# Cross attention: the normalisation and the masked high copies of q on ScalarE, x filled by a transfer within SBUF

## The chip, the core and the metric

The kernel runs on one core of a Trainium2 chip. The core has five engines that run side by side and wait for each other by semaphores: TensorE (matrix products), VectorE, ScalarE, GpSimd, and SyncE, which here only issues transfers. SBUF is the working memory of 128 partitions; PSUM takes TensorE's results. The metric is the time of one execution on the device in microseconds (us); less is better.

## What is computed

A decoder of two layers on x, 32 batches of 128 tokens of width 256. Each of the six steps ends with a residual and a normalisation of each token's row. The change lies in the cross attention, which stands once in each layer (16 heads of width 16, keys and values from a context of the same size):

```python
x = _layernorm(x + _L0_attn_ref(x, ...))
x = _layernorm(x + _L0_xattn_ref(x, ctx_1024, ctx_1024, ...))   # layer 0
x = _layernorm(x + _L0_ffn_ref(x, ...))
x = _layernorm(x + _L1_attn_ref(x, ...))
x = _layernorm(x + _L1_xattn_ref(x, ctx_1024, ctx_1024, ...))   # layer 1
x = _layernorm(x + _L1_ffn_ref(x, ...))

def _layernorm(x, axis=-1, eps=1e-05):
    m = jnp.mean(x, axis=axis, keepdims=True)
    v = jnp.var(x, axis=axis, keepdims=True)
    return (x - m) / jnp.sqrt(v + eps)
...
q = split_heads(query @ Wq.T + bq)
k = split_heads(key @ Wk.T + bk)
v = split_heads(value @ Wv.T + bv)
scores = jnp.einsum('bhqd,bhkd->bhqk', q, k) / np.sqrt(HEAD_DIM).astype(np.float32)
attn = jax.nn.softmax(scores, axis=-1)
ctx = jnp.einsum('bhqk,bhkd->bhqd', attn, v)
...
return ctx @ Wo.T + bo
```

## The kernel before

The function `cross_attention` is called twice, as stage L0x and stage L1x. Each call goes through 16 pairs of batches (`NP = 16`, 256 tokens each). Every engine has its program written out by hand: a function `step(p, ...)` says what it does for pair p, in this order and no other, and `over_pairs_deep` runs it for p = 0 to 15 (steps 2 to 13 as a loop of two). An engine does its instructions one after the other; a wait of one holds all behind it.

Values are kept as two half-precision parts, high and low (`hi`, `lo`), so that a product is three matrix products. A pair's scores are made in four blocks n = 0 to 3 (two halves of the heads, two batches). For each block TensorE writes first scores into A in two halves of four heads (L1049), VectorE takes their maxima (L949, `neg_max`) and A is free again; TensorE also makes the full scores S (L291), subtracts the maxima (L1064), and ScalarE takes two exponentials, one in full and one in half precision (L900, L901). The low part of these (`probc_lo`, L818) is made by VectorE for blocks 0 and 2 and by GpSimd for 1 and 3. TensorE multiplies by the values into O.

For the next pair, p+1, the same step projects q, k and v into one PSUM tile, MP. ScalarE makes q's high part (L884), VectorE its low part (L956). To keep heads apart, each part is copied four times, each time with the rows of other heads multiplied by zero (`mask_heads`, L282): the high copies `q_heads_hi` by VectorE, the low ones by GpSimd. A semaphore `heads_high` tells TensorE that the four are there.

For earlier pairs the step finishes what was begun. The output projection and the residual r of pair p-1 come at the end of step p (L138), with VectorE's moments (L144, L147); GpSimd then makes `rstd`, the inverse root of variance plus eps (L153, L156). The normalised rows `xn` of pair p-2 are made in step p by VectorE (`tail_apply`, two instructions, L165), TensorE transposes them (L184) into MT, ScalarE copies xn into x (L177) and the transposed tile's high part into xT (L191), and VectorE makes its low part (L196).

The orders that matter here, for step p:

- VectorE: maximum of block 0 (two halves), xn of p-2, low part of q of p+1, four high copies, maximum of block 1, then normalisation by the sums, `probc_lo` of block 0, and on to blocks 2 and 3.
- ScalarE: q's high part of p+1, exponentials of block 0, copy of x and high part of xT for p-2, exponentials of block 1, k's high part, and so on.
- TensorE: A and S of block 0, q projection of p+1, maxima of block 0, values of block 3 of p-1, transposes of xn of p-2, first half of A of block 1, S of block 1, k projection of p+1, second half of A, maxima of block 1, and on.
- GpSimd: `probc_lo` of block 1, low copies of q, `rstd` of p-1, `probc_lo` of block 3, bias on x, low part of v, low part of the context (`cc_lo`).
- SyncE: the load of the context of pair p+2.

Of the kernel before, what the change touches and what calls it, by code (L numbers as in the profile page):

```python
# [8 lines left out]
ALU = mybir.AluOpType  # L9
# [3 lines left out]
P = 128  # L13
# [25 lines left out]
def after(eng, sem, count):  # L39

    if isinstance(count, int) and count <= 0:
        return
    eng.wait_ge(sem, count)
# [28 lines left out]
def pair_tiles(p):  # L72
    return bass.ds(p * 2, 2)
# [37 lines left out]
class Tail:  # L111
# [4 lines left out]
    def __init__(self, sem, sb):  # L116
        self.r = sb("r", [P, 2, D])
        self.stats = sb("stats", [P, 2, 6])
        self.moments = sb("moments", [P, 2, 2])
        self.vare = sb("vare", [P, 2])  # L120
        self.rstd = sb("rstd", [P, 2])
        self.xn = sb("xn", [P, 2, D])
        self.y_done = sem("y_done")
        self.r_done = sem("r_done")
        self.moments_done = sem("moments_done")
        self.vare_done = sem("vare_done")
        self.rstd_done = sem("rstd_done")
        self.xn_done = sem("xn_done")
        self.x_stored = sem("x_stored")
        self.xT_done = sem("xT_done")  # L130
        self.xT_high = sem("xT_high")
        self.xT_low = sem("xT_low")
# [17 lines left out]
def tail_rstd(pool, mem, tl, p):  # L150

    after(pool, tl.moments_done, 2 * p + 2)
    pool.tensor_tensor(tl.vare[:], tl.moments[:, :, 1], mem.eps, ALU.add)\  # L153
        .then_inc(tl.vare_done, 1)
    after(pool, tl.vare_done, p + 1)
    pool.tensor_tensor(tl.rstd[:], tl.vare[:], mem.neg_half, ALU.pow).then_inc(tl.rstd_done, 1)  # L156


def tail_apply(dve, tl, p, r, xn_used):
# [589 lines left out]
def cross_attention(nc, mem, tag, ctxT_in, wq, wk, wv, wo, bq, bk, bv, bo):  # L749
# [4 lines left out]
    with ExitStack() as ctx:  # L754
# [40 lines left out]
        @block.sync  # L795
        def _(sp):
            def load(p, k, u):
                after(sp, ct_low, p - 1)
                sp.dma_start(ct[u][:], ctxT_in[:, :, pair_tokens(p)]).then_inc(ct_loaded[u], 16)

            def step(p, k, u, before, more):
                if more >= 2:
                    load(p + 2, k + 1, u)

            for dst, src in ((b_q, bq), (b_k, bk), (b_v, bv.to_broadcast([P, D])), (b_o, bo.to_broadcast([P, D]))):
                sp.dma_start(dst[:], src).then_inc(bias_loaded, 16)
            w.load(sp, WQ, wq)
            w.load(sp, WK, wk)
            load(0, 0, 0)
            w.load(sp, WV, wv)  # L810
            w.load(sp, WO, wo)
            load(1, 0, 1)
            over_pairs_deep(sp, step)

        def prob_lo(eng, p, n, done):

# [5 lines left out]
        def _(pool):  # L822
# [17 lines left out]
            def step(p, k, u, before, more):  # L840
                if more:
                    after(pool, q_low, 2 * p + 4)
                prob_lo(pool, p, 1, low_odd)
                if more:
                    split_q(p + 1, 1 - u)
                if before:
                    tail_rstd(pool, mem, tl, p - 1)
                prob_lo(pool, p, 3, low_odd)
                if more:
                    after(pool, tl.r_done, p)  # L850
                    add_bias(p + 1, 1 - u)
                    v_lo(p + 1, 1 - u)
                if more >= 2:
                    ct_lo(p + 2, u)
# [13 lines left out]
            pool.wait_ge(bias_loaded, 16 * 4)  # L868
            add_bias(0, 0)
            over_pairs_deep(pool, step)  # L870
            tail_rstd(pool, mem, tl, NP - 1)

        @block.scalar
        def _(act):
# [4 lines left out]

            def q_hi(p):  # L880
                after(act, q_done, p + 1)
                after(act, heads_high, p)
                for m in range(DB):
                    act.activation(q_cut.hi[:, m, :], MP[:, m, :], ACT.Identity, bias=b_q[:, m:m + 1])\  # L884
                        .then_inc(q_high, 1)

            def k_hi(p, u):
                after(act, k_done, p + 1)
# [19 lines left out]
            def step(p, k, u, before, more):  # L908
                if more:
                    q_hi(p + 1)  # L910
                exp(p, 0)
                if before >= 2:
                    tail_copy_x(act, mem, tl, p - 2)
                    tail_xT_high(act, mem, tl, p - 2, MT[:])
                exp(p, 1)
                if more:
                    k_hi(p + 1, 1 - u)
                if before:
                    ctxT_hi(p - 1)
                exp(p, 2)  # L920
                exp(p, 3)
                if more:
                    v_hi(p + 1, 1 - u)
                if more >= 2:
                    ct_hi(p + 2, k + 1, u)
# [3 lines left out]
            ct_hi(0, 0, 0)  # L929
            act.wait_ge(bias_loaded, 16 * 4)  # L930
            q_hi(0)
            w.high(act, WV)
            k_hi(0, 0)
            v_hi(0, 0)
            w.high(act, WO)
            ct_hi(1, 0, 1)
            over_pairs_deep(act, step)
            tail_copy_x(act, mem, tl, NP - 2)
            tail_xT_high(act, mem, tl, NP - 2, MT[:])
            ctxT_hi(NP - 1)  # L940
            tail_copy_x(act, mem, tl, NP - 1)
            tail_xT_high(act, mem, tl, NP - 1, MT[:])

        @block.vector
        def _(dve):
# [6 lines left out]
            def split_q(p, u):  # L952
                after(dve, q_high, 2 * p + 2)
                after(dve, heads_low, p)
                for m in range(DB):
                    dve.scalar_tensor_tensor(q_cut.lo[:, m, :], MP[:, m, :], b_q[:, m:m + 1], q_cut.hi[:, m, :],  # L956
                                             ALU.add, ALU.subtract).then_inc(q_low, 1)
                mask_heads(dve, mem.half_mask, q_heads[u].hi, q_cut.hi, heads_high)

            def k_lo(p, u):  # L960
                after(dve, k_high, 2 * p + 2)
# [22 lines left out]

            def residual(p, u):
                after(dve, xb_ready, p + 1)
                tail_residual(dve, tl, p, MT[:], xb[u][:])
                tail_stats(dve, tl, p, tl.r)

            def step(p, k, u, before, more):  # L990
                maximum(p, 0)
                if before >= 2:
                    tail_apply(dve, tl, p - 2, tl.r, tl.x_stored)
                if more:
                    split_q(p + 1, 1 - u)
                maximum(p, 1)
# [20 lines left out]
            k_lo(0, 0)  # L1017
            add_bv(0)
            over_pairs_deep(dve, step)
            tail_apply(dve, tl, NP - 2, tl.r, tl.x_stored)  # L1020
            normalize(NP - 1, 1)
            tail_xT_low(dve, mem, tl, NP - 2, MT[:])
            ctxT_lo(NP - 1)
            residual(NP - 1, 1)
            tail_apply(dve, tl, NP - 1, tl.r, tl.x_stored)
            tail_xT_low(dve, mem, tl, NP - 1, MT[:])

        @block.tensor
        def _(pe):
# [12 lines left out]

            def first_scores(p, n, u, a):
                blk, tok = n % 2, slice((n // 2) * P, (n // 2 + 1) * P)
                after(pe, heads_high, p + 1)
                after(pe, k_high, 2 * p + 2)
                after(pe, max_done, 2 * (4 * p + n) + a)
                for s in range(4):
                    last = pe.matmul(A[:, s, :], q_heads[u].hi[ROWS[a], s, blk, tok], k_T[u].hi[ROWS[a], blk, tok],  # L1049
                                     start=True, stop=True)  # L1050
                last.then_inc(a_done, 1)
# [1338 lines left out]
```

## Time and profile before

| what | value |
|---|---|
| median of 3 runs | 2850.75 us (2847.87 to 2858.95) |
| the profiled execution | 2849.2 us, its span 2847.4 us |
| busy in the span: TensorE, VectorE, ScalarE, GpSimd | 2052.5, 1840.6, 1129.9, 1298.8 us |
| stage L0x (542 to 915 us of the span) | 373 us |
| stage L1x (2123 to 2492 us) | 369 us |

The busy time of an engine is the sum over all stages. What a change is worth in one stage is read from the order of the instructions there: which engine waits, for how long, and for whom. The profile names the instruction that ended a wait. TensorE's granted clock is a share of 2.4 GHz; it has two levels, 2.4 and 1.2 GHz, and a mean between 0.5 and 1.0 says how the stretch was divided between them.

### The profile page before, as it was taken

What the parts mean: (1) busy time and instruction counts of PE and PEld (TensorE: products, weight loads), DVE (VectorE), ACT (ScalarE), POOL (GpSimd) and SP (SyncE); (2) the same over time, 40 slices, a digit from 0 to 9 for tenths busy, and PEclk for the clock granted to TensorE, in tenths of its full rate; (3) what the DMA queues carried; (4) which work ended last, traced back from release to release, by engine and by line L of the source; (5) the groups of instructions that cost most, each with busy time, mean ns of one, the idle gap of its engine ahead of it and who ended that gap; (6) DMA issues with size and microseconds to landing.
All of it is one profiled execution on the core that took longest, in us unless ns stands there. A gap on an engine that the chain in (4) does not pass through costs nothing. (4 is left out here: it accounts for less than half of the span.)

```text
span 2847.4 us, 60714 instructions
## 1 busy us (share of the span) xinstructions
PE 2052.5 (72%) x21300; PEld 1652.6 (58%) x21301; DVE 1840.6 (65%) x3208; ACT 1129.9 (40%) x1880; POOL 1298.8 (46%) x1140
## 2 busy tenths in 40 slices
PE   5666666487877127999999999947757788711585
PEld 3444444365655016999999999936635666511474
DVE  6999998478886794434444434356647888756554
ACT  2333323255554213444444444434425555420343
POOL 4555454345443643545454545432124554450464
PEclk7677677689997558999999999968979999855798
DMA  2000000100000642333232323230010000051120
GB/s 65 16 22 15 15 22 8 34 13 11 14 8 1 207 149 39 49 50 48 49 49 49 50 48 50 43 72 12 0 33 13 12 11 11 1 177 61 54 70 26
DMA packets 94501, 119.35 MB, mean 42 GB/s; under 512 B 10620, under 2 KB 82943, under 8 KB 94400
## 3 DMA queue, kind: packets, MB, share of 16 engines
q0 software_dynamic: 31680, 48.25, 9.6%
q1 hardware_dynamic: 53920, 60.55, 6.8%
q10 hardware_dynamic: 8800, 9.18, 1.0%
q8 instruction: 66, 1.08, 0.2%
q14 instruction: 35, 0.29, 0.0%
HBM read 77.56 MB, written 42.21 MB: 42 GB/s over the span
## 5 line engine op out<-in xcount | busy, mean ns | idle before, releaser
L1673 POOL DMA_INDIRECT x_kept<-L_y,L_token x142 | 251.1, 1769 | 353.7 <-DVE L_gate L1788 234.5
L1782 DVE TENSOR_TENSOR L_hT_lo<-L_h,L_hT_hi 128x512 f16<-128x512 f32 x330 | 228.6, 693 | 227.1 <-ACT L_hT_hi L1748 227.1
L219 PE MATMUL L_YB<-L_down_hi,L_hT_hi 128*128 x1320 | 360.7, 273 | 15.3 <-DVE L_r L1807 14.1
L219 PE MATMUL L_HB<-L_xT_hi,L_up_hi 128*128 128x256 f16 x1320 | 361.6, 274 | 11.4 <-DVE L_xT_lo L1776 11.4
L220 PE MATMUL L_HB<-L_xT_lo,L_up_hi 128*128 128x256 f16 x1320 | 361.4, 274 | 0.0
L221 PE MATMUL L_HB<-L_xT_hi,L_up_lo 128*128 128x256 f16 x1320 | 361.2, 274 | 0.0
L220 PE MATMUL L_YB<-L_down_lo,L_hT_hi 128*128 x1320 | 360.5, 273 | 0.0
L221 PE MATMUL L_YB<-L_down_hi,L_hT_lo 128*128 x1320 | 360.5, 273 | 0.0
L1643 POOL DMA_INDIRECT L_rows<-gated_rows,L_token x188 | 188.1, 1001 | 189.5 <-SPq L1581 133.0
L1738 ACT ACTIVATE L_xT_hi<-L_XB 128x512 f16<-128x512 f32 x94 | 56.4, 600 | 471.9 <-PE L_XB L1692 323.2
L1747 ACT ACTIVATE L_h<-L_HB 128x512 f32<-128x512 f32 x330 | 196.5, 596 | 99.3 <-PE L_HB L221 90.0
L1827 DVE TENSOR_SCALAR L_y<-L_YB,L_gate 128x256 f32<-128x256 f32 x142 | 62.2, 480 | 250.7 <-PE L_YB L221 244.9
L1748 ACT ACTIVATE L_hT_hi<-L_HB 128x512 f16<-128x512 f32 x330 | 195.1, 591 | 0.0
L409 POOL TENSOR_TENSOR ga_attc_lo<-ga_att,ga_attc_hi 128x1024 f16<-128x1024 f32 x64 | 136.7, 2136 | 71.4 <-ACT ga_attc_hi L472 71.4
L219 PEld LDWEIGHTS L_YB<-L_down_hi,L_hT_hi 128*128 128x128 f16 x1320 | 129.4, 98 | 36.2 <-issue 21.2
L578 DVE TENSOR_TENSOR_SCAN ga_decay<-ga_GB,ga_diagonals 128x1024 f32<-128x1024 f32 x64 | 146.2, 2285 | 6.4 <-PE ga_GB L661 2.4
L219 PEld LDWEIGHTS L_HB<-L_xT_hi,L_up_hi 128*128 x1320 | 129.6, 98 | 30.8 <-issue 16.1
L221 PEld LDWEIGHTS L_HB<-L_xT_hi,L_up_lo 128*128 x1320 | 129.7, 98 | 15.6
L220 PEld LDWEIGHTS L_HB<-L_xT_lo,L_up_hi 128*128 x1320 | 129.7, 98 | 15.2
L220 PEld LDWEIGHTS L_YB<-L_down_lo,L_hT_hi 128*128 128x128 f16 x1320 | 129.3, 98 | 15.2 <-issue 0.2
L221 PEld LDWEIGHTS L_YB<-L_down_hi,L_hT_lo 128*128 128x128 f16 x1320 | 129.4, 98 | 14.9
L949 DVE TENSOR_REDUCE L0x_neg_max<-L0x_A 128x4 f16<-128x512 f32 x128 | 87.9, 686 | 48.3 <-PE L0x_A L1049 46.6
(450 smaller groups left out, 6405.7 us busy)
## 6 DMA issues: line engine op xcount, KB each, us to landing
gated_rows<-L_x ACTq DMA_DIRECT2D x2, 4224.0 KB, 17.0
x_kept<-L_x SPq DMA_DIRECT2D x2, 4096.0 KB, 14.6
r_raw<-in_L_ffn_up_w SPq DMA_DIRECT2D x16, 512.0 KB, 4.2
r_raw<-in_L_ffn_down_w SPq DMA_DIRECT2D x16, 512.0 KB, 4.4
r_raw<-in_L_ffn_W SPq DMA_DIRECT2D x16, 512.0 KB, 4.0
ga_xt<-in_xT SPq DMA_DIRECT2D x16, 256.0 KB, 2.9
ga_xb<-in_x SPq DMA_DIRECT2D x16, 256.0 KB, 2.8
L0x_ct<-in_ctxT SPq DMA_DIRECT2D x16, 256.0 KB, 2.7
```

Of the source, the lines that this page charges most:

```text
L219: pe.matmul(out, s_hi, m_hi, start=start, stop=False)
L220: pe.matmul(out, s_hi, m_lo, start=False, stop=False)
L221: return pe.matmul(out, s_lo, m_hi, start=False, stop=stop)
L409: pool.tensor_tensor(att_cut[n % 2].lo[:], att[n % 2][:], att_cut[n % 2].hi[:], ALU.subtract)\
L578: dve.tensor_tensor_scan(decay[n % 2][:].rearrange("p h t -> p (h t)"), GB[:].rearrange("p h t -> p (h t)"), diagonals[:].rearrange("p h t ...
L949: dve.tensor_reduce(neg_max[n % 2][:, 4 * a:4 * a + 4], A[:], AX.X, ALU.max, negate=True)\
L1643: pool.indirect_dma_start(rows[u][:, t, :], None, gated_rows, token(s, t)).then_inc(rows_loaded[u], 16)
L1673: pool.indirect_dma_start(x_rows, token(s, t), y[s % RING][:, t, :], None, compute_op=ALU.add).then_inc(added, 16)
L1747: act.activation(h32[g % 2][:], bank[:], gelu)
L1748: act.activation(hT[u % 2].hi[:, 2 * g:2 * g + 2, :], bank[:], gelu).then_inc(h_high, 1)
L1782: dve.tensor_tensor(hT[u % 2].lo[:, 2 * g:2 * g + 2, :], h32[g % 2][:], high, ALU.subtract)\
L1827: done = dve.tensor_scalar(y[u][:, t, :], YB[:, t, 0:D], gate[u][:, t, :], None, ALU.mult)
```

## The change

Three pieces of work change hands, in both cross-attention stages and there only.

1. xn is made by ScalarE (`tail_apply_act`) instead of VectorE, as r times `rstd` plus a shift. GpSimd makes the shift, minus the mean times `rstd`, with two more small operations around `rstd` (`tail_shift`).
2. The four high copies of q are made by ScalarE, two behind the exponentials of block 0 and two behind those of block 2; `heads_high` now counts copies, four for each pair.
3. x is filled from xn by a transfer that SyncE issues (`tail_send_x`), instead of ScalarE's copy; the next xn waits until it has landed.

```diff
+def tail_shift(pool, mem, tl, p):
+    after(pool, tl.moments_done, 2 * p + 2)
+    pool.tensor_tensor(tl.minus_mean[:], mem.zeros32[:, 0:2], tl.moments[:, :, 0], ALU.subtract)
+    tail_rstd(pool, mem, tl, p)
+    after(pool, tl.rstd_done, p + 1)
+    pool.tensor_tensor(tl.shift[:], tl.minus_mean[:], tl.rstd[:], ALU.mult).then_inc(tl.shift_done, 1)
+
+def tail_apply_act(act, tl, p):
+    after(act, tl.shift_done, p + 1)
+    after(act, tl.x_stored, 16 * p)
+    after(act, tl.xT_done, p)
+    for j in range(2):
+        act.activation(tl.xn[:, j, :], tl.r[:, j, :], ACT.Identity, bias=tl.shift[:, j:j + 1],
+                       scale=tl.rstd[:, j:j + 1]).then_inc(tl.xn_done, 1)
+
+def tail_send_x(sp, mem, tl, p):
+    after(sp, tl.xn_done, 2 * p + 2)
+    sp.dma_start(mem.x[:, pair_tiles(p), 0:D], tl.xn[:]).then_inc(tl.x_stored, 16)
...
         def _(sp):
             def step(p, k, u, before, more):
                 if more >= 2:
                     load(p + 2, k + 1, u)
+                if before >= 2:
+                    tail_send_x(sp, mem, tl, p - 2)
...
         def _(pool):
                 if before:
-                    tail_rstd(pool, mem, tl, p - 1)
+                    tail_shift(pool, mem, tl, p - 1)
                 prob_lo(pool, p, 3, low_odd)
...
         def _(act):
+            def split_q(p, u, heads):
+                after(act, q_high, 2 * p + 2)
+                for h in heads:
+                    act.activation(q_heads[u].hi[:, h, :, :], q_cut.hi[:], ACT.Copy,
+                                   scale=mem.half_mask[:, h:h + 1]).then_inc(heads_high, 1)
...
                 if more:
                     q_hi(p + 1)
                 exp(p, 0)
+                if more:
+                    split_q(p + 1, 1 - u, (0, 1))
                 if before >= 2:
-                    tail_copy_x(act, mem, tl, p - 2)
+                    tail_apply_act(act, tl, p - 2)
                     tail_xT_high(act, mem, tl, p - 2, MT[:])
                 exp(p, 1)
...
                 exp(p, 2)
+                if more:
+                    split_q(p + 1, 1 - u, (2, 3))
                 exp(p, 3)
...
         def _(dve):
             def split_q(p, u):
...
-                mask_heads(dve, mem.half_mask, q_heads[u].hi, q_cut.hi, heads_high)
...
             def step(p, k, u, before, more):
                 maximum(p, 0)
-                if before >= 2:
-                    tail_apply(dve, tl, p - 2, tl.r, tl.x_stored)
                 if more:
                     split_q(p + 1, 1 - u)
                 maximum(p, 1)
...
         def _(pe):
-                after(pe, heads_high, p + 1)
+                after(pe, heads_high, HG * (p + 1))
```

ScalarE, from the start of a step in the loop of stage L0x. In these lists `L_x` is x, `L_xT_hi` the high part of xT, `const` the masks; ISA and REGISTER_ALU rows are the engine's own waits and counting. Before:

```order
L884 ACTIVATE L0x_q_hi<-L0x_MP,L0x_bq 128x256 x2
L43 ISA
L900 ACTIVATE L0x_prob<-L0x_S 128x1024
L901 ACTIVATE L0x_probc_hi<-L0x_S 128x1024
L43 ISA
L177 ISA
L177 ACTIVATE L_x<-L0x_xn 128x2x256
L43 REGISTER_ALU
L191 ISA
L191 ACTIVATE L_xT_hi<-L0x_MT 128x2x256
```

And now:

```order
L915 ACTIVATE L0x_q_hi<-L0x_MP,L0x_bq 128x256 x2
L43 ISA
L937 ACTIVATE L0x_prob<-L0x_S 128x1024
L938 ACTIVATE L0x_probc_hi<-L0x_S 128x1024
L43 REGISTER_ALU
L921 ACTIVATE L0x_q_heads_hi<-L0x_q_hi,const 128x512 x2
L43 REGISTER_ALU x2
L174 ACTIVATE L0x_xn<-L0x_r,L0x_shift,L0x_rstd 128x256 x2
L216 ISA
L216 ACTIVATE L_xT_hi<-L0x_MT 128x2x256
```

Two masked copies and the two instructions of xn stand between the exponentials of block 0 and the high part of xT, where the copy of x stood.

VectorE in the same step, from the second half of the maximum of block 0 to the maximum of block 1. Before:

```order
L949 TENSOR_REDUCE L0x_neg_max<-L0x_A 128x4
L43 REGISTER_ALU
L43 ISA
L165 TENSOR_SCALAR L0x_xn<-L0x_r,L0x_moments,L0x_rstd 128x256 x2
L43 ISA
L956 SCALAR_TENSOR_TENSOR L0x_q_lo<-L0x_MP,L0x_bq,L0x_q_hi 128x256 x2
L282 TENSOR_SCALAR L0x_q_heads_hi<-L0x_q_hi,const 128x512 x4
L43 ISA
L949 TENSOR_REDUCE L0x_neg_max<-L0x_A 128x4
```

And now:

```order
L991 TENSOR_REDUCE L0x_neg_max<-L0x_A 128x4
L43 ISA
L998 SCALAR_TENSOR_TENSOR L0x_q_lo<-L0x_MP,L0x_bq,L0x_q_hi 128x256 x2
L43 ISA
L991 TENSOR_REDUCE L0x_neg_max<-L0x_A 128x4
```

Of what stood between the two maxima only the low part of q is left. TensorE's order is the same before and after.

## Rows read from the trace of the kernel before

**Rows 1.** Busy time by stretch, both stages: stretch, length, each engine, clock, transfers.
```profile
542.00:915.00 373.00, 293.62 (x3805) 219.56 (x3803) 289.90 (x499) 187.32 (x267) 179.99 (x173) 0.88 0.03 10
2123.00:2492.00 369.00, 287.16 (x3804) 215.33 (x3802) 289.43 (x499) 187.22 (x267) 179.73 (x173) 0.90 0.03 10
```

**Rows 2.** Timeline, VectorE, one pair: start, duration (us), line, operation, tiles, [idle before].
```profile
707.29 0.69 DVE L949 TENSOR_REDUCE L0x_neg_max<-L0x_A 128x4 f16<-128x512 f32 x1 [0.49 <-PE L0x_A L1049]
707.90 2.89 DVE L165 TENSOR_SCALAR L0x_xn<-L0x_r,L0x_moments,L0x_rstd 128x256 f32<-128x256 f32 x2
...
711.50 2.10 DVE L282 TENSOR_SCALAR L0x_q_heads_hi<-L0x_q_hi,const 128x512 f16<-128x512 f16 x4
...
714.91 0.69 DVE L949 TENSOR_REDUCE L0x_neg_max<-L0x_A 128x4 f16<-128x512 f32 x1 [0.71 <-PE L0x_A L1049]
```

**Rows 3.** Timeline, VectorE, the pair after that one.
```profile
731.06 0.69 DVE L949 TENSOR_REDUCE L0x_neg_max<-L0x_A 128x4 f16<-128x512 f32 x1 [0.49 <-PE L0x_A L1049]
...
738.25 0.69 DVE L949 TENSOR_REDUCE L0x_neg_max<-L0x_A 128x4 f16<-128x512 f32 x1 [0.70 <-PE L0x_A L1049]
```

**Rows 4.** Timeline, TensorE, the same stretch as rows 2.
```profile
709.41 0.18 PE L219 MATMUL L0x_O<-L0x_v_hi,L0x_probc_hi 128*128 128x17 f16 x1 [0.29 <-POOL L0x_probc_lo L818]
...
710.85 0.65 PE L184 MATMUL L0x_MT<-const,L0x_xn 128*128 128x128 f32 x4 [0.67 <-DVE L0x_xn L165]
711.43 0.28 PE L1049 MATMUL L0x_A<-L0x_kT_hi,L0x_q_heads_hi 64*128 64x128 f16 x2
...
713.07 0.28 PE L219 MATMUL L0x_MP<-L0x_cc_hi,L0x_w_hi 128*128 128x256 f16 x1 [0.59 <-POOL L0x_cc_lo L830]
...
714.48 0.39 PE L1049 MATMUL L0x_A<-L0x_kT_hi,L0x_q_heads_hi 64*128 64x128 f16 x4
```

**Rows 5.** Timeline, ScalarE, the same stretch.
```profile
708.71 0.84 ACT L884 ACTIVATE L0x_q_hi<-L0x_MP,L0x_bq 128x256 f16<-128x256 f32 x2 [0.95 <-PE L0x_MP L221]
...
711.25 0.65 ACT L177 ACTIVATE L_x<-L0x_xn 128x512 f32 x1
```

**Rows 6.** Timeline, ScalarE, two copies back to back ahead of it.
```profile
706.61 0.63 ACT L895 ACTIVATE L0x_v_hi<-L0x_v 128x512 f16<-128x512 f32 x1
707.13 0.63 ACT L878 ACTIVATE L0x_cc_hi<-L0x_ct 128x512 f16<-128x512 f32 x1
```

**Rows 7.** Groups by line, shapes apart, ScalarE: count, busy us, mean ns, idle before.
```profile
L884 ACT ACTIVATE L0x_q_hi<-L0x_MP,L0x_bq 128x256 f16<-128x256 f32 x32 | 13.4, 470 | 24.2 <-PE L0x_MP L221 24.2
...
L2042 ACT ACTIVATE wa_probT_hi<-wa_PB 128x256 f16<-128x256 f32 x16 | 6.1, 384 | 9.4 <-PE wa_PB L2181 9.4
```

**Rows 8.** Timeline, ScalarE, in the last layer (L1753).
```profile
2677.73 1.09 ACT L1753 ACTIVATE L_y<-L_r,L_shift,L_rstd 128x256 f32<-128x256 f32 x2 [2.75 <-DVE L_shift L1820]
```

**Rows 9.** Timeline, GpSimd, the same stretch as rows 2.
```profile
706.29 0.20 POOL L153 TENSOR_TENSOR L0x_vare<-L0x_moments,const 128x2 f32<-128x2 f32 x1 [5.18 <-DVE L0x_moments L147]
706.57 0.70 POOL L156 TENSOR_TENSOR L0x_rstd<-L0x_vare,const 128x2 f32<-128x2 f32 x1
707.23 2.13 POOL L818 TENSOR_TENSOR L0x_probc_lo<-L0x_prob,L0x_probc_hi 128x1024 f16<-128x1024 f32 x1
```

**Rows 10.** Timeline, ScalarE, ahead of block 3's exponential.
```profile
728.13 1.02 ACT L900 ACTIVATE L0x_prob<-L0x_S 128x1024 f32<-128x1024 f32 x1 [4.39 <-PE L0x_S L1064]
```

**Rows 11.** The page's transfers by line: count, KB each, median us to landing.
```profile
L0x_ct<-in_ctxT SPq DMA_DIRECT2D x16, 256.0 KB, 2.7
```

**Rows 12.** Busy time by stretch, two pairs.
```profile
707.99:731.75 23.76, 19.21 (x243) 14.41 (x241) 18.86 (x33) 11.86 (x17) 11.78 (x12) 0.86 0.04 11
731.75:752.98 21.23, 16.79 (x243) 12.78 (x241) 18.18 (x34) 11.74 (x17) 10.96 (x12) 1.00 0.04 12
```

**Rows 13.** Timeline, VectorE, second pair of the first stage.
```profile
582.79 0.69 DVE L949 TENSOR_REDUCE L0x_neg_max<-L0x_A 128x4 f16<-128x512 f32 x1 [2.36 <-PE L0x_A L1049]
```

**Rows 14.** Busy time by stretch, the time between that pair's two maxima of block 1.
```profile
580.43:583.48 3.05, 2.32 (x13) 1.24 (x11) 0.69 (x2) 0.00 (x0) 0.00 (x0) 0.50 0.28 86
```

**Rows 15.** Line L165 alone, first stage: count, duration ns min/median/max, first and last start.
```profile
L165 DVE TENSOR_SCALAR L0x_xn<-L0x_r,L0x_moments,L0x_rstd x32: 401/1360/2198, 598.0 to 922.7; 128x256 f32<-128x256 f32 x32
```

More of the change, by code:

```diff
@@ L128, in __init__ @@
         self.xn_done = sem("xn_done")
+        self.minus_mean, self.shift, self.shift_done = sb("minus_mean", [P, 2]), sb("shift", [P, 2]), sem("shift_done")
         self.x_stored = sem("x_stored")
@@ L813, in _ @@
             over_pairs_deep(sp, step)
+            tail_send_x(sp, mem, tl, NP - 2)
+            tail_send_x(sp, mem, tl, NP - 1)
+            sp.wait_ge(tl.x_stored, 16 * NP)
         def prob_lo(eng, p, n, done):
@@ L870, in _ @@
             over_pairs_deep(pool, step)
-            tail_rstd(pool, mem, tl, NP - 1)
+            tail_shift(pool, mem, tl, NP - 1)
         @block.scalar
@@ L881, in q_hi @@
                 after(act, q_done, p + 1)
-                after(act, heads_high, p)
+                after(act, heads_high, HG * p)
+                after(act, q_low, 2 * p)
                 for m in range(DB):
@@ L931, in _ @@
             q_hi(0)
+            split_q(0, 0, range(HG))
             w.high(act, WV)
@@ L937, in _ @@
             over_pairs_deep(act, step)
-            tail_copy_x(act, mem, tl, NP - 2)
+            tail_apply_act(act, tl, NP - 2)
             tail_xT_high(act, mem, tl, NP - 2, MT[:])
             ctxT_hi(NP - 1)
-            tail_copy_x(act, mem, tl, NP - 1)
+            tail_apply_act(act, tl, NP - 1)
             tail_xT_high(act, mem, tl, NP - 1, MT[:])
@@ L986, in residual @@
                 after(dve, xb_ready, p + 1)
+                after(dve, tl.xn_done, 2 * p)
                 tail_residual(dve, tl, p, MT[:], xb[u][:])
@@ L1019, in _ @@
             over_pairs_deep(dve, step)
-            tail_apply(dve, tl, NP - 2, tl.r, tl.x_stored)
             normalize(NP - 1, 1)
@@ L1024, in _ @@
             residual(NP - 1, 1)
-            tail_apply(dve, tl, NP - 1, tl.r, tl.x_stored)
             tail_xT_low(dve, mem, tl, NP - 1, MT[:])
```

## The prediction

> **What bounds the kernel now.** I read the totals first, then one pair of sequences on each engine. The change touches only the two cross-attention stages, 373 and 369 us of the span; VectorE is busy for 290 us of the first and 289 of the second, ScalarE for 187 of each [rows 1]. So VectorE is the fullest engine by a little, and ScalarE is half idle. The totals do not say who waits for whom, so I walk through one pair (p in the code) in order of time. I set t = 0 at 707.98, where VectorE ends its second maximum of block 0 (707.29 + 0.69) [rows 2]. From there to the end of the second maximum of block 1, 714.91 + 0.69 = 715.60, VectorE needs 7.62 us [rows 2]. The next pair needs 738.94 - 731.75 = 7.19 [rows 3]. The two kinds of pair alternate. In this stretch VectorE does the normalisation (2.89) and the four masked copies (2.10) [rows 2]; everything that the change moves lies here.
>
> TensorE's order in this stretch is what matters: values of the pair before, four transposes of the normalised rows xn, the first scores of block 1 (tile A), the full scores, the k projection, the second half of A. It waited 0.67 us for xn, started the transposes 0.06 after xn ended (707.90 + 2.89 = 710.79), and wrote A 0.58 later [rows 2, 4]. VectorE's next maximum reads A. So **xn stands on the way to the next maximum**, through TensorE's queue, on whichever engine it is computed.
>
> **The change, part by part.**
> VectorE loses 2.89 + 2.10 = 4.99 us in this pair; in others the normalisation is shorter, and I take 4.8 as the mean. What is late next is not VectorE: after the low part of q, its next instruction is the maximum of block 1, which needs A, which needs the transposes, which need xn.
>
> ScalarE now makes xn, behind q's high part, both exponentials of block 0 and two of the four masked copies. The first three stand as before: the instruction after the second exponential starts at 711.25, t = 3.27 [rows 5]. There the x copy stands now; a masked copy takes its place. No row shows a masked copy on ScalarE. The nearest is a copy of the same 128x512 from SBUF, 0.63 long, the next instruction starting 0.52 after it [rows 6]. The scale is now a column, one number for each partition; a 128x256 form with a bias column takes 470 ns, one without 384 [rows 7]. So 0.09 is added: a step of 0.61, two copies 1.22, and xn starts at t = 4.49. Its two instructions, with a scale and a bias column on 128x256, are the form that the last layer already runs, 1.09 for the two [rows 8]. xn ends at t = 5.58, where VectorE ended it at 710.79, t = 2.81.
>
> From there with TensorE's own steps: transposes at 5.64, A at 6.22 (+0.58), and VectorE reads A 0.43 after TensorE starts a group of four (714.48 to 714.91) [rows 2, 4]. The first maximum of block 1 therefore starts at 6.65. TensorE goes on with the full scores and the k projection. From A to the end of the scores the rows show at most 1.05 (711.43 to 713.07 less the wait of 0.59); their ends overlap what follows, so I take 0.75 as an estimate and keep 1.05 for the range. The projection and the way to the second A take 714.48 - 713.07 = 1.41 [rows 4]. So: 6.97, 8.38, VectorE at 8.81, end at 9.50. Against 7.62 and 7.19 that is 1.88 and 2.31 **later, 2.1 us in the mean**.
>
> GpSimd gets two small operations, on 128x2, before its low part of block 3. A like one starts 0.28 before its successor; so 0.56 more, and the low part ends at 707.23 + 2.13 + 0.56, t = 1.94 [rows 9]. TensorE's values wait for it (709.41 today [rows 4]), but end near t = 2.7, still 2.9 before xn. The k projection's input from GpSimd arrived at 713.07, t = 5.09 [rows 4]; with 0.56 more, 5.65, it is under the 6.97. Both are covered by the wait for xn.
>
> The other two masked copies, 1.22, stand between the exponentials of blocks 2 and 3, where ScalarE waits 4.39 for scores [rows 10]: nothing. Without that cover they would cost 1.22 a pair, 32 us in all.
>
> The transfer of x, 256 KB, runs beside everything; a load of that size lands in 2.7 us [rows 11], and the next xn, which must wait for it, is a whole pair (over 21 us [rows 12]) away. On SyncE's queue the load of the context for pair p+3 now stands behind the send of pair p-2, which waits for ScalarE at t = 5.58. That load is needed at the end of the next step, most of a pair later, so the 2.7 fits. If the transfer took over 21 us, each pair would grow by the excess.
>
> From the end of block 1 to the next t = 0, VectorE's and TensorE's orders are unchanged; there I expect only the shift.
>
> **TensorE's clock.** One pair at a granted clock of 1.00 (2.4 GHz) takes 21.23; the one before it takes 23.76 at 0.86 [rows 12], a part of it at 1.2 GHz. In that pair TensorE had waited 0.29, 0.67 and 0.59 in the stretch above [rows 4]. The wait for xn now grows from 0.67 to about 2.9, so more falls are to be expected, and some will reach the k projection. What that costs is seen in the second pair of the first stage: VectorE waited 2.36 for the second A at a clock of 0.50 [rows 13, 14] against 0.71 at full clock [rows 2], 1.65 more. Bounds: 0 (falls as frequent as now) to 1.65 in the first half plus about 1.2 more in the second (half of 23.76 - 21.23). I take 0.9, a little over half of the 1.65. The Trainium skill, TensorE: Matmul & The Clock Gate, section What's actually happening, says that the clock is throttled by default and that activity releases it; by that the longer wait pulls towards the upper bound.
>
> **The sum.** 13 pairs a stage (p = 2 to 14) have all of this, 26 in both: 26 x 2.1 = 55. The last pair of each stage has no masked copies, 2.1 - 1.2 = 0.9, so 2 in both. The first two pairs have no xn and win perhaps half of the 2.1 that the copies took, 4 in all; each end loses 0.56 on GpSimd [rows 9], 0.3 on ScalarE (1.09 against 2 x 0.40 [rows 8, 15]) and up to 1 for the last transfer, near 4 in both. These two cancel. Clock: 26 x 0.9 = 23. Together 80 on the profiled execution's 2849.2, 2929; the median of the runs is 1.5 above that execution, so **2930**.
>
> **A rule weighed.** On VectorE the two instructions of xn take 2.89, though one alone has been as short as 0.401 (median 1.36) [rows 2, 15]; on ScalarE the two take 1.09 [rows 8]. The Trainium skill, ScalarE: Activation LUTs, section Rules for kernel authors, sends adds and multiplies to VectorE, up to about three times faster. Read at its limit, 3 x 0.401 = 1.2 for each instruction would make 2.4 instead of 1.09, and the sum an estimated 34 us higher, 2964. The row is of the same form, so it decides and this case gets no chance: what hurts here is not the price on ScalarE but the place in its queue.
>
> **Rivals.**
> (a) VectorE's relief counts in full. For: it is the fullest engine, and nearly always busy in the stretch. The gain is 26 x 4.8 = 125, so 2726, faster. Against: it needs A at about t = 2.5, so xn at t = 1.5, before ScalarE has even finished the exponentials. Break-even is xn at 5.58 - 2.1 = 3.5; that could come only if the exponentials and copies ran much shorter than their rows. Chance 0.07.
> (b) Shift and recovery cancel: a later stretch of the pair wins the 2.1 us back, because an engine that lags today has caught up by then. Against: the order there is VectorE and TensorE in turn, with nothing taken away. About 2851. Chance 0.05.
> (c) Cheap copies, no more clock falls: copies and xn at the 0.42 that q's high part shows for one (0.84 for two [rows 5]) put xn at 3.27 + 4 x 0.42 = 4.95, a shift of 2.1 - 0.63 = 1.47 a pair: 38 + 2, so 2891. Chance 0.10.
> (d) Falls in nearly every pair, in both halves, and 1.05 for the scores: 2.4 + 1.65 + 1.2 = 5.2 a pair, 135 + 2, so 2988. Chance 0.18, taken from 2960 up.
> The forecast, between 2895 and 2960, has 0.60.
>
> **How the numbers follow.** The range goes from (c), less the 4 of the ends, to (d), 2886 to 2990; outside lie (a) and (b), 0.12. A measurement here can tell about 0.5%, some 14 us, from no change. Slower by more than that: 0.60 + 0.18 + 0.10 = 0.88. Within: 0.05. Faster: 0.07.
>
> **What would show it.** In the trace after: TensorE waiting about 2.9 us for xn, released by ScalarE, once a pair; VectorE waiting for A before the first maximum of block 1, where it waits for nothing now; 9.5 us instead of 7.2 and 7.6 from t = 0 to the end of block 1 at full clock; less busy VectorE by about 4.8 a pair; a lower granted clock in both stages; no wait for the transfer. I am wrong if xn ends before t = 3.5, if TensorE's transposes do not hold up A, or if the rest of the pair shrinks.

## The result: slower by 4.4%, and the profile after

The changed kernel takes 2975.95 us (median) against 2849.31 us of the kernel before on the same chip: a ratio of 1.0437, with a 95% interval of 1.0415 to 1.0459. That is inside the range of 2886 to 2990 and 46 us above the predicted 2930, but outside the 2895 to 2960 of the forecast itself: it lies where the prediction put rival (d), with a chance of 0.18. The span of the profiled execution grew from 2847.4 to 2973.5 us, by 126.

The totals of the page after show what the change did to each engine:

```profile
PE 2116.7 (71%) x21300; PEld 1680.0 (56%) x21301; DVE 1694.8 (57%) x3016; ACT 1223.6 (41%) x2040; POOL 1305.5 (44%) x1204
```

VectorE lost 145.8 us of work (1840.6 before), ScalarE gained 93.7 (1129.9 before), and the kernel got longer. So I walk through the pair again, with the same names: t = 0 is the end of the second maximum of block 0. The pair shown begins at 731.92 (731.23 + 0.69). VectorE's timeline after, same columns as [rows 2], which answers to it:

```profile
731.23 0.69 DVE L991 TENSOR_REDUCE L0x_neg_max<-L0x_A 128x4 f16<-128x512 f32 x1 [0.49 <-PE L0x_A L1087]
733.68 0.88 DVE L998 SCALAR_TENSOR_TENSOR L0x_q_lo<-L0x_MP,L0x_bq,L0x_q_hi 128x256 f16<-128x256 f32 x2 [1.75 <-ACT L0x_q_hi L915]
739.40 0.69 DVE L991 TENSOR_REDUCE L0x_neg_max<-L0x_A 128x4 f16<-128x512 f32 x1 [4.85 <-PE L0x_A L1087]
743.49 0.69 DVE L991 TENSOR_REDUCE L0x_neg_max<-L0x_A 128x4 f16<-128x512 f32 x1 [3.39 <-PE L0x_A L1087]
```

Between the low part of q and the first maximum of block 1 VectorE now waits 4.85 us for A, and before the second maximum another 3.39; before the change it waited for nothing ahead of the first and 0.71 ahead of the second [rows 2]. The second maximum ends at 744.18, t = 12.26; before it was 7.62 and 7.19 [rows 2, 3].

ScalarE's timeline in the same pair; it answers to [rows 5]:

```profile
732.81 0.84 ACT L915 ACTIVATE L0x_q_hi<-L0x_MP,L0x_bq 128x256 f16<-128x256 f32 x2 [1.14 <-PE L0x_MP L246]
...
734.44 1.03 ACT L938 ACTIVATE L0x_probc_hi<-L0x_S 128x1024 f16<-128x1024 f32 x1
735.34 1.35 ACT L921 ACTIVATE L0x_q_heads_hi<-L0x_q_hi,const 128x512 f16<-128x512 f16 x2
736.56 1.10 ACT L174 ACTIVATE L0x_xn<-L0x_r,L0x_shift,L0x_rstd 128x256 f32<-128x256 f32 x2
738.96 0.60 ACT L216 ACTIVATE L_xT_hi<-L0x_MT 128x512 f32 x1 [1.29 <-PE L0x_MT L209]
```

The two masked copies start at 735.34, t = 3.42, xn at 736.56, and xn ends at 737.66, t = 5.74. TensorE, as in [rows 4]:

```profile
737.72 1.11 PE L209 MATMUL L0x_MT<-const,L0x_xn 128*128 128x128 f32 x4 [3.19 <-ACT L0x_xn L174]
738.76 0.39 PE L1087 MATMUL L0x_A<-L0x_kT_hi,L0x_q_heads_hi 64*128 64x128 f16 x2
...
740.58 0.40 PE L244 MATMUL L0x_MP<-L0x_cc_hi,L0x_w_hi 128*128 128x256 f16 x1
...
743.05 0.39 PE L1087 MATMUL L0x_A<-L0x_kT_hi,L0x_q_heads_hi 64*128 64x128 f16 x4
```

TensorE waits 3.19 us for xn. Behind it, the transposes take 1.04 to the first A (0.58 before), A and the scores 1.82, the k projection to the second A 2.47 (1.41 before). The reason is in the granted clock; three stretches, the whole pair, its part from t = 0 to the second maximum, and a part of that, columns as in [rows 12]:

```profile
731.92:759.27 27.35, 20.53 (x243) 14.55 (x241) 14.12 (x27) 14.73 (x22) 11.84 (x14) 0.81 0.06 19
731.92:744.18 12.26, 7.64 (x69) 4.95 (x66) 2.27 (x6) 5.45 (x9) 5.19 (x4) 0.72 0.14 43
735.96:742.79 6.83, 5.08 (x25) 3.10 (x26) 0.69 (x1) 2.30 (x5) 1.15 (x2) 0.50 0.24 77
```

From 735.96 to 742.79 the clock is at 0.50, which is 1.2 GHz: it falls while TensorE waits, and the transposes, the first A, the scores and most of the k projection lie in it. GpSimd is not late in this; its rows answer to [rows 9]:

```profile
731.43 0.19 POOL L166 TENSOR_TENSOR L0x_shift<-L0x_minus_mean,L0x_rstd 128x2 f32<-128x2 f32 x1
731.58 2.12 POOL L848 TENSOR_TENSOR L0x_probc_lo<-L0x_prob,L0x_probc_hi 128x1024 f16<-128x1024 f32 x1
...
735.96 1.15 POOL L860 TENSOR_TENSOR L0x_cc_lo<-L0x_ct,L0x_cc_hi 128x512 f16<-128x512 f32 x1
```

The low part of block 3 ends at t = 1.78, the low part of the context (735.96 + 1.15) at t = 5.19, both well ahead of what TensorE does with them. And in the waits of both kernels between 610 and 880 us of the span (who waited for whom: us in all, times, longest), first after, then before:

```profile
DVE L0x_neg_max L991 <- PE L0x_A L1087: 100.4, 50, 4.9
...
PE L0x_MT L209 <- ACT L0x_xn L174: 33.2, 10, 3.5
```

```profile
DVE L0x_neg_max L949 <- PE L0x_A L1049: 28.1, 48, 0.8
...
PE L0x_MT L184 <- DVE L0x_xn L165: 7.6, 12, 0.7
```

No wait for the transfer of x is among them. VectorE's waits for A grew from 28.1 us in 48 to 100.4 in 50.

The period of a pair: in the first stage the second maxima of block 0 of pairs 2 and 15 end at 598.08 and 888.78 before, 595.34 and 949.45 after. Thirteen pairs, so 22.36 and 27.24 us each, 4.88 more; the second stage gives 22.23 and 27.32. The thirteen pairs of both stages add 13 x 4.88 + 13 x 5.09 = 130; the span grew by 126. The first two pairs of the stages win 3.5 of it in both, the last pairs and the ends lose 4.5, and what follows the second stage, which the change does not touch, is 5 us shorter in this execution (339.9 against 345.0). Of the 4.88, the stretch from t = 0 to the end of the second maximum of block 1 has 4.94 (12.37 against 7.43), and the rest of the pair nothing (14.87 against 14.93). These four, and such means below, are means over pairs 2 to 14 of the first stage, worked out from the ends of VectorE's maxima in its timeline.

### The profile page after: what moved, and what is told of

It is laid out like the page before. It is cut to its first block and busy times, and to the rows that moved or that the text cites. A ratio compares the mean times of both kernels' runs of the same rounds, so it can differ in the third digit from the quotient of the medians.

```text
span 2973.5 us, 60840 instructions
## 1 busy us (share of the span) xinstructions
PE 2116.7 (71%) x21300; PEld 1680.0 (56%) x21301; DVE 1694.8 (57%) x3016; ACT 1223.6 (41%) x2040; POOL 1305.5 (44%) x1204
## 5 line engine op out<-in xcount | busy, mean ns | idle before, releaser
L991 DVE TENSOR_REDUCE L1x_neg_max<-L1x_A 128x4 f16<-128x512 f32 x128 | 88.0, 687 | 153.4 <-PE L1x_A L1087 151.7
L991 DVE TENSOR_REDUCE L0x_neg_max<-L0x_A 128x4 f16<-128x512 f32 x128 | 88.0, 687 | 152.9 <-PE L0x_A L1087 151.7
```

The lines of the kernel that those rows point to most:

```text
L991: dve.tensor_reduce(neg_max[n % 2][:, 4 * a:4 * a + 4], A[:], AX.X, ALU.max, negate=True)\
```

## Experiments

I held three theories. Theory 1: the place in the queue; xn stands late on ScalarE, TensorE waits for it, and its clock falls because it waits. Theory 2: the transfer of x, or another contention. Theory 3: the amount of work moved to ScalarE. All kernels below were timed beside the kernel before (2848.88, 2848.11 and 2849.41 in the three groups).

**xn ahead of the masked copies.** The same work, one place exchanged:

```diff
                 exp(p, 0)
+                if before >= 2:
+                    tail_apply_act(act, tl, p - 2)
                 if more:
                     split_q(p + 1, 1 - u, (0, 1))
                 if before >= 2:
-                    tail_apply_act(act, tl, p - 2)
                     tail_xT_high(act, mem, tl, p - 2, MT[:])
```

> The changed kernel with one move on ScalarE: the two instructions of xn go ahead of the two masked copies, behind the exponentials of block 0. The work on every engine stays the same. Theory 1 (place in the queue: TensorE waits for xn, and its clock falls because it waits): xn ends 1.25 us earlier, at t = 4.5 instead of 5.7, TensorE's wait for it shrinks from about 3.2 to 1.9; 26 x 1.25 = 33 us, 2943, and if the falls of the clock get rarer too, down to 2876. Theory 2 (the transfer of x, or another contention, slows the stage): no change, 2976. Theory 3 (the amount of work on ScalarE): no change, 2976.

Measured: 2974.36 us, ratio 1.0441 (1.0412 to 1.0469): nothing won, and the 2943 or less of theory 1 did not come. But xn is earlier, as meant. TensorE's transposes and two maxima of VectorE in the pair with t = 0 at 731.65, and the clock in two stretches of this pair:

```profile
736.22 1.12 PE L209 MATMUL L0x_MT<-const,L0x_xn 128*128 128x128 f32 x4 [1.98 <-ACT L0x_xn L174]
```

```profile
737.91 0.69 DVE L992 TENSOR_REDUCE L0x_neg_max<-L0x_A 128x4 f16<-128x512 f32 x1 [3.64 <-PE L0x_A L1088]
742.40 0.69 DVE L992 TENSOR_REDUCE L0x_neg_max<-L0x_A 128x4 f16<-128x512 f32 x1 [3.80 <-PE L0x_A L1088]
```

```profile
735.83:742.66 6.83, 6.15 (x30) 3.50 (x30) 0.95 (x2) 2.15 (x4) 1.01 (x1) 0.50 0.25 77
746.07:752.90 6.83, 6.79 (x84) 5.32 (x85) 4.41 (x9) 4.16 (x7) 4.55 (x5) 0.50 0.00 0
```

The wait for xn is 1.98 instead of 3.19, and the first maximum starts 1.2 us earlier (t = 6.26 instead of 7.48). But the clock still falls in the wait, and the rest of the pair now takes 15.8 in the mean instead of 14.9. A second fall in the later part is not new by itself: the granted clock shows one in 16 of the 26 pairs 2 to 14 of both stages before the change, in 17 after it, and in all 26 of this run, where it also lasts longer. The later part of the pair shown, first in the changed kernel, then in this run:

```profile
744.18:759.27 15.09, 12.89 (x174) 9.60 (x175) 11.85 (x22) 9.28 (x13) 6.65 (x10) 0.89 0.00 0
```

```profile
743.09:759.10 16.01, 13.81 (x173) 10.56 (x174) 11.90 (x23) 9.39 (x13) 6.59 (x10) 0.79 0.00 0
```

What the place won (1.0 us a pair), the more frequent and longer later falls took (0.9). Why they come in every pair here is not shown. This run does not by itself tell theory 1 from theories 2 and 3, so the clock had to be held up.

**Matrix products in TensorE's wait.** Twelve products whose result is overwritten, ahead of the transposes:

```diff
                 if before >= 2:
+                    after(pe, tl.r_done, p - 1)
+                    for _ in range(12):
+                        pe.matmul(MT[:], w.cut[WQ].hi[:, 0, 0:P], w.cut[WO].hi[:], start=True, stop=True)
                     tail_transpose(pe, mem, tl, p - 2, MT)
```

> The changed kernel with 12 extra matrix products of 512 columns in each pair, ahead of the transposes, where TensorE otherwise waits for xn. They write a tile that the transposes then overwrite, so nothing of the result changes. At full clock they take about 2.6 us of a wait of 3.2. Theory 1: xn is as late as before (t = 5.7), but the clock no longer falls behind the wait; the second maximum of block 1 ends at about 9.7 instead of 12.3, 26 x 2.6 = 68 us, 2908, granted clock near 1.00 in the first half of the pair. If the clock has no part in it: 2976 or some us more. Theory 2: 2976.

Measured: 2921.94 us, ratio 1.0250 (1.0223 to 1.0276), 54 us less than the changed kernel (theory 1 expected 68), by nothing but more work for TensorE. Its timeline in the pair with t = 0 at 725.18, VectorE's second maximum, and the stretch to its end:

```profile
727.63 2.75 PE L1147 MATMUL L0x_MT<-L0x_w_hi 128*128 128x512 f16 x12
730.97 0.66 PE L209 MATMUL L0x_MT<-const,L0x_xn 128*128 128x128 f32 x4 [0.59 <-ACT L0x_xn L174]
...
733.95 0.39 PE L1087 MATMUL L0x_A<-L0x_kT_hi,L0x_q_heads_hi 64*128 64x128 f16 x4
```

```profile
734.38 0.69 DVE L991 TENSOR_REDUCE L0x_neg_max<-L0x_A 128x4 f16<-128x512 f32 x1 [1.70 <-PE L0x_A L1087]
```

```profile
725.18:735.07 9.89, 7.88 (x81) 4.83 (x78) 2.26 (x6) 5.45 (x9) 5.20 (x4) 1.00 0.17 53
```

xn is as late as in the changed kernel (transposes at t = 5.79), but the clock is 1.00 and the second maximum ends at 9.89 instead of 12.26. So of the 4.94 us, 2.46 (9.89 - 7.43) are the wait for xn, and 2.48 (12.37 - 9.89) are the clock that falls in it. Pairs 2 to 14 of this run take 24.98 us each in the first stage and 24.76 in the second, so they win 13 x 2.26 + 13 x 2.56 = 63; some 6 of it go to the last pair of each stage, where q has no copies to make, xn is not late and the products only delay it (10.22 instead of 7.51 and 10.45 instead of 7.52).

**Both together,** xn ahead of the copies and seven products, the two diffs above on top of each other:

```diff
                 exp(p, 0)
+                if before >= 2:
+                    tail_apply_act(act, tl, p - 2)
...
+                    after(pe, tl.r_done, p - 1)
+                    for _ in range(7):
+                        pe.matmul(MT[:], w.cut[WQ].hi[:, 0, 0:P], w.cut[WO].hi[:], start=True, stop=True)
```

> xn ahead of the masked copies (as in the first run) and 7 extra matrix products of 512 columns ahead of the transposes, about 1.5 us of a wait of 2.0. The question is why the earlier xn alone won nothing. Theory 1: because the clock still fell, and fell a second time in the later part of every pair; with the clock held up, the 1.25 us come out: the second maximum of block 1 ends at 8.7 instead of 9.9, 26 x 1.2 = 31 us below the run with the filler alone (2922): 2890. If the place of xn did not matter at all (theory 4: something else behind xn ends last): 2920.

Measured: 2883.79 us, ratio 1.0115 (1.0091 to 1.0139). The stretch from t = 0 to the second maximum, at full clock:

```profile
715.29:723.96 8.67, 6.80 (x76) 4.33 (x73) 2.25 (x6) 5.34 (x9) 5.21 (x4) 1.00 0.19 60
```

8.67 instead of 9.89: with the clock held up, the place of xn is worth 38 us, about what its 1.22 us a pair give (26 x 1.22 = 32; five products fewer in the last pairs are part of the rest). Without the products the same exchange was worth nothing. A fourth theory, that something else ends last whatever the place of xn, falls.

**The copies back on VectorE,** xn still on ScalarE:

```diff
-                if more:
-                    split_q(p + 1, 1 - u, (0, 1))
...
-                if more:
-                    split_q(p + 1, 1 - u, (2, 3))
...
+                mask_heads(dve, mem.half_mask, q_heads[u].hi, q_cut.hi, heads_high)
```

> The changed kernel with the four masked high copies back on VectorE; xn stays on ScalarE and x is still filled by the transfer. xn ends at t = 4.5. Theory 1: like the run with xn ahead of the copies, 2943 down to 2876, since VectorE has room for the copies (2.1 us) while it waits for A. Theory 2: 2976. Theory 3: the copies are about half of the added work on ScalarE; 2910.

Measured: 2955.63 us, ratio 1.0373 (1.0347 to 1.0399). xn ends at 4.5, but most of the gain is lost again to the clock; theory 1 expected at most 2943, a miss by the same under-estimate of the clock. Theories 2 and 3 missed too (2976 and 2910), so this run decides nothing by its time alone. One pair of this run had no fall in the stretch, the next one had. The stretch from t = 0 to the second maximum in these two:

```profile
697.15:705.75 8.60, 5.27 (x69) 3.80 (x66) 5.11 (x9) 4.24 (x7) 4.73 (x4) 1.00 0.20 61
720.22:731.52 11.30, 8.04 (x69) 5.07 (x66) 5.50 (x9) 4.24 (x7) 5.30 (x4) 0.70 0.15 46
```

8.60 at 1.00, 11.30 at 0.70, with the same instructions and xn equally late (t = 4.44 and 4.36): 2.7 us, which I put down to the fall.

**xn back on VectorE,** the copies on ScalarE and the transfer of x stay, GpSimd without its two small operations:

```diff
-                    tail_shift(pool, mem, tl, p - 1)
+                    tail_rstd(pool, mem, tl, p - 1)
...
-                    tail_apply_act(act, tl, p - 2)
                     tail_xT_high(act, mem, tl, p - 2, MT[:])
...
+            def apply_x(p):
+                tail_apply(dve, tl, p, tl.r, tl.x_stored, 16)
...
                 maximum(p, 0)
+                if before >= 2:
+                    apply_x(p - 2)
```

> The changed kernel with xn back on VectorE, and GpSimd without the two small operations; the masked copies stay on ScalarE, x is still filled by the transfer. Theory 1: xn ends at about t = 2.9 as in the kernel before; the time returns to that of the kernel before, 2835 to 2855, although VectorE no longer makes the copies, because the k projection waits for GpSimd's low part of the context at t = 5. Theory 2 (the transfer): it stays well above 2850. Theory 3 (amount of work on ScalarE, two thirds of it stays): 2930.

Measured: 2840.20 us, ratio 0.9968 (0.9954 to 0.9981). The whole loss is gone with the transfer and the copies still in place, so theory 2 falls, and with it theory 3 in the form in which it was put. VectorE and TensorE in the pair with t = 0 at 704.98:

```profile
704.90 2.88 DVE L190 TENSOR_SCALAR L0x_xn<-L0x_r,L0x_moments,L0x_rstd 128x256 f32<-128x256 f32 x2
...
711.85 0.69 DVE L988 TENSOR_REDUCE L0x_neg_max<-L0x_A 128x4 f16<-128x512 f32 x1 [2.30 <-PE L0x_A L1090]
```

```profile
707.84 0.66 PE L209 MATMUL L0x_MT<-const,L0x_xn 128*128 128x128 f32 x4 [0.66 <-DVE L0x_xn L190]
...
710.01 0.28 PE L244 MATMUL L0x_MP<-L0x_cc_hi,L0x_w_hi 128*128 128x256 f16 x1 [0.54 <-POOL L0x_cc_lo L860]
```

The second maximum ends at 7.56, as before the change: the k projection waits 0.54 for GpSimd's `cc_lo`, so VectorE's relief by the copies finds nothing to shorten. Pairs 2 to 14 take 22.31 and 22.37 us in the two stages, against 22.36 and 22.23 before: the 9 us that this run is faster do not lie there.

**xn first on ScalarE.** All the work of the changed kernel, xn ahead of q's high part:

```diff
             def step(p, k, u, before, more):
+                if before >= 2:
+                    tail_apply_act(act, tl, p - 2)
                 if more:
                     q_hi(p + 1)
                 exp(p, 0)
                 if more:
                     split_q(p + 1, 1 - u, (0, 1))
                 if before >= 2:
-                    tail_apply_act(act, tl, p - 2)
                     tail_xT_high(act, mem, tl, p - 2, MT[:])
```

> The changed kernel with xn as the first thing of ScalarE's step, ahead of q's high part: the work on every engine is that of the changed kernel. Theory 1: xn ends at about t = 1, TensorE does not wait for it; the second maximum of block 1 is set by the k projection, which waits for GpSimd's low part of the context until t = 5.2, and ends at 7.1 to 7.8; 2845 to 2865. Theory 3 (amount of work on ScalarE): 2976.

Measured: 2854.38 us, ratio 1.0025 (1.0011 to 1.0040). The amount of work on ScalarE is that of the changed kernel, and the time is 121.6 us less: theory 3 falls, the place decides. TensorE in the pair with t = 0 at 705.23:

```profile
707.70 0.64 PE L209 MATMUL L0x_MT<-const,L0x_xn 128*128 128x128 f32 x4
...
710.58 0.28 PE L244 MATMUL L0x_MP<-L0x_cc_hi,L0x_w_hi 128*128 128x256 f16 x1 [1.27 <-POOL L0x_cc_lo L860]
...
711.99 0.39 PE L1088 MATMUL L0x_A<-L0x_kT_hi,L0x_q_heads_hi 64*128 64x128 f16 x4
```

No wait for xn; the transposes follow the values. What is late now is `cc_lo`: 1.27 us.

**And the low part of the context ahead on GpSimd:**

```diff
+                if more >= 2:
+                    ct_lo(p + 2, u)
                 if more:
                     after(pool, tl.r_done, p)
                     add_bias(p + 1, 1 - u)
                     v_lo(p + 1, 1 - u)
-                if more >= 2:
-                    ct_lo(p + 2, u)
```

> As the run with xn first, and on GpSimd the low part of the context stands ahead of the bias on x and the low part of v, 2.4 us earlier. If the k projection waits for it (theory 1), the second maximum of block 1 ends at 6.7 instead of 7.1 to 7.8: 20 us less, 2830. If not, no change against the run with xn first.

Measured: 2815.30 us, ratio 0.9887 (0.9864 to 0.9910), better than both kernels. The second maximum ends at 6.4 in the mean instead of 7.7, where 6.7 was expected; 26 x 1.3 = 34 of the 39 us that it wins on the run before it, where 20 were expected.

**VectorE's later work moved into its wait** (on top of that):

```diff
+                if before:
+                    normalize(p - 1, 1)
-                maximum(p, 1)
-                if before:
-                    normalize(p - 1, 1)
+                maximum(p, 1, (0,))
                 prob_lo(dve, p, 0, low_even)
+                maximum(p, 1, (1,))
```

> As the run before it, and VectorE uses the room that the moved work left: the normalisation by the sums of the pair before goes ahead of the first maximum of block 1, and the low part of block 0 between its two halves. Both stood behind the second maximum, 1.8 us. Theory 1: TensorE sets the second maximum at 6.7 as before, and the rest of the pair gets about 1.5 shorter: 26 x 1.5 = 40 us, 2790. If VectorE is not what sets the rest of the pair, no change, 2830.

Measured: 2822.05 us, ratio 0.9916 (0.9893 to 0.9938): no gain, the expected 40 us did not come. The first maximum of block 2 ends 1.1 us earlier (8.3 instead of 9.4 from t = 0), and by the end of the pair nothing of it is left (21.52 and 21.15 us a pair in the two stages, 21.25 and 21.37 in the run before it). TensorE's waits for GpSimd's low parts, first in this run, then in the one before it, between 610 and 880 us:

```profile
PE L0x_O L244 <- POOL L0x_probc_lo L848: 22.5, 26, 1.1
```

```profile
PE L0x_O L244 <- POOL L0x_probc_lo L848: 8.2, 13, 1.1
```

They grow from 8.2 to 22.5 us, by thirteen waits of about 1.1. GpSimd's low part of block 1 takes over as what is late: in the pair with t = 0 at 704.13 it starts at 713.39, t = 9.26, and in the run before it at t = 9.27 (708.92 - 699.65), no earlier.

**The copies back on VectorE in the best version,** the one with xn first and the low part of the context ahead:

```diff
-                if more:
-                    split_q(p + 1, 1 - u, (0, 1))
...
-                if more:
-                    split_q(p + 1, 1 - u, (2, 3))
...
+                mask_heads(dve, mem.half_mask, q_heads[u].hi, q_cut.hi, heads_high)
```

> The version with xn first and the low part of the context early (2815), with the four masked high copies back on VectorE. The question is what relieving VectorE of them is worth where nothing else is late. Theory 1: nothing; the copies (1.4 to 2.1 us) fit into what VectorE now waits between the low part of q and the second maximum of block 1 (0.8 and 1.7), and TensorE's second A, after the k projection, still sets that maximum: 2810 to 2825. If VectorE's relief counts in full (rival a): 26 x 2 = 52 us more, 2867.

Measured: 2848.92 us, ratio 0.9995 (0.9982 to 1.0008): 34 us slower than without this edit, where I expected nothing and rival (a) in full would have given 52. VectorE in the pair with t = 0 at 709.64, and TensorE's second A:

```profile
712.14 3.20 DVE L307 TENSOR_SCALAR L0x_q_heads_hi<-L0x_q_hi,const 128x512 f16<-128x512 f16 x4
715.27 0.68 DVE L986 TENSOR_REDUCE L0x_neg_max<-L0x_A 128x4 f16<-128x512 f32 x1
```

```profile
716.00 0.39 PE L1083 MATMUL L0x_A<-L0x_kT_hi,L0x_q_heads_hi 64*128 64x128 f16 x4 [0.89 <-DVE L0x_neg_max L986]
```

The four copies take 3.20 us here, not the 2.10 of [rows 2]; the first maximum starts at 5.63, later than A was ready, and TensorE waits 0.89 for it. In the mean of both stages the second maximum ends at 7.4 instead of 6.4, which is 25 of the 34 us. So moving the copies to ScalarE is worth 34 us once xn and `cc_lo` are out of the way, part of it because the copies take longer here. Where xn or `cc_lo` is late they were not worth that: with xn on VectorE, the copies and the transfer together gave 9 us, and in the changed kernel, with the copies ahead of xn, their move cost 20 (2975.95 against 2955.63).

## Why the prediction was right, and where it missed

**The direction and the mechanism held.** The step "xn stands on the way to the next maximum, through TensorE's queue" was shown by two runs: xn back on VectorE or first on ScalarE takes the loss away, and no other part of the change had to be undone. The size was too small: 80 us were forecast and 127 measured.

**The walk along ScalarE held nearly to the number.** Two masked copies were put at 1.22, and they take 736.56 - 735.34 = 1.22; xn was put at 1.09, measured 1.10; its end at t = 5.58, measured 5.74, because ScalarE came to the first copy 0.15 later. At full clock (the run with twelve products) the second maximum ends at 9.89; 9.50 was predicted. The rest of this difference is the 0.75 taken for the scores, where [rows 4] gave 1.05 as the bound: the measured way from the transposes to the second A, 733.95 - 730.97 = 2.98, less 0.59 for the transposes and 1.41 for the projection is 0.98. The term for the waits was 2.1 us a pair, measured 2.46: 9 us too little in the sum.

**The term for the clock is the step that failed.** I put it at 0.9 us a pair, "a little over half of the 1.65", 23 us in all. The runs showed 2.48 a pair, 64 us. Three things were wrong in it. First, the pair that was taken as a pattern, at 0.86, has its fall in the later part. Its two parts in the kernel before:

```profile
707.98:715.60 7.62, 5.34 (x69) 3.81 (x66) 6.91 (x12) 3.67 (x6) 4.95 (x4) 1.00 0.12 34
715.60:731.75 16.15, 13.88 (x174) 10.61 (x175) 11.96 (x24) 8.18 (x11) 6.84 (x8) 0.79 0.00 0
```

The waits of 0.29, 0.67 and 0.59 that the prediction named beside it brought no fall in the stretch where they stand, in none of the 26 pairs. The falls of the changed kernel in this stretch are new ones, and not more of the old. Second, I took the falls as hitting about half of the pairs; in the first stage after the change, every pair from 2 to 14 takes between 12.1 and 12.7 to the second maximum, none the 9.9 that full clock gives. Third, I priced a fall by the k projection alone, 1.65, but the fall comes ahead of it: the transposes, the first A and the scores run at 1.2 GHz too. These are the missing 41 us. The Trainium skill, TensorE: Matmul & The Clock Gate, section What's actually happening, says that activity releases the throttle, which pointed to the upper bound, and the trace agrees: the granted clock from t = 0 to the second maximum is 0.72 in the changed kernel, and 1.00 with products in the wait.

**The rest of the pair** was expected to be only shifted: 14.87 against 14.93, right. The upper rival (d) came near the time with a part that did not happen: its 1.2 in the second half of the pair is not there, its 1.65 in the first was too little. That the two errors nearly cancel, 5.2 us a pair against 4.94, is luck.

**The covers held.** GpSimd's two small operations (low part of block 3 ends at 1.78, put at 1.94), the transfer, and the later copies (ScalarE still waits 3.29 behind them for the scores of block 3) cost nothing.

```profile
755.73 1.02 ACT L937 ACTIVATE L0x_prob<-L0x_S 128x1024 f32<-128x1024 f32 x1 [3.29 <-PE L0x_S L1102]
```

**Rivals.** (a) The relief of VectorE did not come in the changed kernel, since A was late; yet the last run shows that a part of it is real, 34 us, in the order of that run. (b) and (c) fell. The row of the same form put the pair of xn at 1.09, and it takes 1.10, so the row was the right choice. The rule weighed against it (the Trainium skill, ScalarE: Activation LUTs, section Rules for kernel authors) sends adds and multiplies to VectorE and would by the prediction's estimate have made the pair 2.4. Its factor of up to about three stands there for bf16, and xn is f32.

## What to carry to other kernels

When work moves to an engine that is half idle, price its place in that engine's queue before its length: with xn at the head of ScalarE's step the whole change costs 6 us, with xn behind two exponentials and two copies 127. Then ask what TensorE does while it waits: here its own slower clock afterwards cost as much as the wait. And an engine's relief pays only when nothing else is late at that point: the 34 us for the copies were measured with xn at the head of ScalarE's step and the low part of the context moved ahead on GpSimd.

## What was not expected of the hardware

The clock answered to filler work: 12 needless products a pair made the kernel 54 us shorter, and exchanging two pieces of work without them nothing, since with the earlier xn the clock also fell in the later part of every pair (0.50 in both stretches shown), in place of 17 of 26. With the products added to that exchange it was 17 of 26 again. The four masked copies on VectorE took 2.10 us in the kernel before, where GpSimd was busy beside them for 1.4 us (the end of `v_lo`, `cc_lo`), and 3.20 in the last run, where it was busy for 2.8 (the end of `cc_lo`, `xb`, `v_lo`). Two on ScalarE took 1.22 in all 26 pairs of the changed kernel that have them ahead of xn. One instruction of the same form on VectorE has been as short as 339 ns, by the view of line L282 alone before, and as long as 1241:

```profile
L282 DVE TENSOR_SCALAR L0x_q_heads_hi<-L0x_q_hi,const x64: 339/381/1241, 540.1 to 871.0; 128x512 f16<-128x512 f16 x64
```

In the trace the long ones stand beside GpSimd's work: of the 128 copies of both stages before, the 62 with no GpSimd instruction beside them took 339 to 350 ns, the 66 others 343 to 1243; in the last run 45 took 339 to 349 and 83 took 345 to 1458. Why they stretch there was not tried.
